# First layer norm of a macaron block: centring in halves, and a new order of copies, loads and gating steps

### What does this kernel compute?

```python
def _layernorm(x, axis=-1, eps=1e-5):
    m = jnp.mean(x, axis=axis, keepdims=True)
    v = jnp.var(x, axis=axis, keepdims=True)
    return (x - m) / jnp.sqrt(v + eps)

def _L0_ffn_ref(x, W_base, b_base, W_router, A, B):
    ...
    logits = x_flat @ W_router.T
    probs = jax.nn.softmax(logits, axis=-1)
    topk_probs, topk_idx = jax.lax.top_k(probs, TOP_K)
    topk_probs = topk_probs / jnp.sum(topk_probs, axis=-1, keepdims=True)
    ...
    h = jnp.einsum('nd,erd->ner', x_flat, A)
    hw = h * combine[:, :, None]
    expert_out = jnp.einsum('ner,eor->no', hw, B) * SCALING
    base_out = x_flat @ W_base.T + b_base
    return (base_out + expert_out).reshape(...)

x = x + 0.5 * _L0_ffn_ref(_layernorm(x), ...)
x = x + _L0_attn_ref(_layernorm(x), ...)
x = x + 0.5 * _L0_ffn_ref(_layernorm(x), ...)
```

### What was edited?

A piece is centred by two instructions of half its channels, and its K part and Gram matrix wait for the halves one after the other. The calls of the first layer norm are put in another order: copies of pieces and of weights stand ahead of gating steps in ScalarE's list, the eighth piece's load (`load_piece(7)`) ahead of the low-rank weights', the ninth's copy ahead of the first evictions, and the third tile's gating ends before its last product. ScalarE gets one small copy at the very start.

```diff
@@ piece_mean
-        ctr_tok[i] = xb_free[k] = pr.emit(DVE, lambda v: v.tensor_tensor(
-            xsl(i), resh(xbuf[k], (NC, 128)), msb[j].unsqueeze(1).broadcast_to([128, NC, 128]), ALU.subtract))
+        for hf in range(2):
+            x = resh(xbuf[k], (NC, 128))[:, hf * 16:hf * 16 + 16, :]
+            ctr_h[(i, hf)] = pr.emit(DVE, lambda v, x=x, hf=hf: v.tensor_tensor(
+                xsl(i, hf), x, msb[j].unsqueeze(1).broadcast_to([128, 16, 128]), ALU.subtract))
+        ctr_tok[i] = xb_free[k] = ctr_h[(i, 1)]
@@ piece_gram
-            ws = [ctr_tok[i], b7_free[0]] if c == 0 else []
+            ws = [ctr_h[(i, c // 16)], b7_free[0]] if c % 16 == 0 else []
@@ piece_k
-            ws = [ctr_tok[i], tk[0], bank_free.get(b)] if c == 0 else [tk[1]] if c == 16 else []
+            ws = [ctr_h[(i, 0)], tk[0], bank_free.get(b)] if c == 0 else [ctr_h[(i, 1)], tk[1]] if c == 16 else []
@@ ahead of the first load
+    pr.emit(ACE, lambda a: a.activation(rcol, onesf[:, 0:4], ACT.Copy), [c_set])
@@ first tile and second
     piece_mean(5)
-    gate_b(0)
+    wcast()
+    load_piece(7)
+    load_half(bs_h[:, 0:2048], resh(f1["bb"], (NC, 128))[:, 0:16, :])
+    load_half(bs_h[:, 2048:4096], resh(f1["bb"], (NC, 128))[:, 16:32, :])
+    for n in range(4):
+        f1_load(n)
+    piece_cast(6)
     for i in range(4):
         piece_a(i)
-    wcast()
-    load_half(bs_h[:, 0:2048], resh(f1["bb"], (NC, 128))[:, 0:16, :])
-    load_half(bs_h[:, 2048:4096], resh(f1["bb"], (NC, 128))[:, 16:32, :])
-    load_piece(7)
-    for n in range(4):
-        f1_load(n)
+    gate_b(0)
     gate_a(0)
-    piece_cast(6)
-    piece_k(0, 5)
-    piece_gram(5)
     piece_mean(6)
-    gate_c(0)
+    piece_cast(7)
     load_piece(8)
-    first(2, 0)
-    piece_cast(7)
-    gate_d(0)
     cast_half()
     bb_tok = cast_half()
     hw_tok[0] = (ACE, bb_tok[1])
+    piece_k(0, 5)
+    piece_gram(5)
+    gate_c(0)
+    first(2, 0)
+    gate_d(0)
+    piece_mean(7)
+    load_piece(9)
     piece_k(0, 6)
     piece_gram(6)
-    piece_mean(7)
-    load_piece(9)
+    piece_cast(8)
     for _ in range(3):
         f1_b()
-    piece_cast(8)
+    piece_k(0, 7)
+    piece_gram(7)
     piece_mean(8)
     load_piece(10)
-    piece_k(0, 7)
-    piece_gram(7)
     gate_r(1)
     for i in range(4, 8):
         piece_a(i)
+    piece_cast(9)
     gate_b(1)
     gate_a(1)
-    piece_cast(9)
     first(1, 1)
@@ third tile
     piece_gram(9)
+    for _ in range(3):
+        f1_b()
     piece_mean(11)
     W[3] = wload(wb_h[3])
-    for _ in range(3):
-        f1_b()
     piece_k(0, 10)
...
     gate_r(2)
-    wcast()
     for i in range(8, 12):
         piece_a(i)
     gate_b(2)
     gate_a(2)
+    wcast()
     first(1, 2)
     gate_c(2)
+    gate_d(2)
     first(2, 2)
...
     W[4] = wload(wb_h[4])
+    for _ in range(3):
+        f1_b()
     f1_k(3, 0)
-    gate_d(2)
     wcast()
     W[5] = wload(wb_h[5])
-    for _ in range(3):
-        f1_b()
```

More of the change, by code:

```diff
@@ L639, in build @@
     ctr_tok = {}
+    ctr_h = {}
     ap_tok = {}
```

### Where does the old version spend its time?

One profiled execution on the slowest core, in us unless ns is written; L12 is line 12 of the kernel. 1 busy time (PEld: TensorE's weight loads), 2 busy tenths in 40 slices (PEclk: granted clock), 3 DMA queues, 4 the chain that ended last, 5 costly groups with the idle time before them and its releaser, 6 DMA issues.

```text
span 2434.5 us, 37489 instructions; the slowest of 8 cores (2422.1 to 2434.5 us)
## 1 busy us (share of the span) xinstructions
PE 2303.2 (95%) x13024; PEld 1161.9 (48%) x13256; DVE 1268.4 (52%) x2129; ACT 1012.3 (42%) x1324; POOL 627.4 (26%) x602
## 2 busy tenths in 40 slices
PE   5799999999999979999999999989999998999998
PEld 5584444444444425555555555434444444444444
DVE  4342212212122466666666666578888237556655
ACT  5443222222222316666666666633444343233331
POOL 0113444444442321111111111144555421000000
PEclk8899999999999989999999999999999999999999
DMA  9736554455474873333333333457777897677774
GB/s 311 243 136 211 178 177 163 159 181 186 178 242 151 286 258 104 105 105 105 105 105 105 104 105 105 146 208 256 264 255 264 295 304 250 226 253 244 246 256 146
DMA packets 115754, 469.83 MB, mean 193 GB/s; under 512 B 13680, under 2 KB 13936, under 8 KB 78192
## 3 DMA queue, kind: packets, MB, share of 16 engines
q1 hardware_dynamic: 97648, 408.69, 50.6%
q0 software_dynamic: 17920, 58.73, 6.1%
HBM read 408.65 MB, written 58.72 MB: 192 GB/s over the span
## 4 chain that ended last, share of the span: by engine, by line
PE 84%; DMA 5%; DVE 3%; issue 2%; DVEq 2%; ACT 2%; SPq 1%; POOL 0%; ACTq 0%; POOLq 0%
PE PS L344 29%; PE PS L570 26%; PE PS L1216 16%; PE PS L1274 4%; PE PS L1255 3%; DVEq L49 2%; DMA arena<-xp 1%; PE PS L684 1%; DMA arena<-x1h 1%; PE PS L426 1%; PE PS L666 1%; DMA arena<-wo 1%; PE PS L359 1%; SPq L44 1%; PE PS L710 1%
## 5 line engine op out<-in xcount | busy, mean ns | idle before, releaser
L344 PE MATMUL PS<-arena 128*128 128x512 bf16 x3605 | 816.0, 381 | 9.9 <-DVE arena L460 5.7
L570 PE MATMUL PS<-arena 128*128 128x512 bf16 x2854 | 638.0, 381 | 14.2 <-DVE arena L466 11.0
L272 ACT ACTIVATE arena<-arena 128x2048 bf16<-128x2048 f32 (+1 forms) x332 | 509.9, 1574 | 309.7 <-DMA arena<-wb 137.9
L344 PEld LDWEIGHTS PS<-arena 128*128 128x128 bf16 x3678 | 360.9, 98 | 442.0 <-issue 18.1
L1216 PE MATMUL PS<-arena 128*128 128x512 bf16 x1963 | 539.9, 379 | 3.6 <-issue 0.2
L570 PEld LDWEIGHTS PS<-arena 128*128 128x128 bf16 x2912 | 285.8, 98 | 358.0 <-issue 17.2
L457 DVE TENSOR_TENSOR PS<-PS,arena 128x512 f32<-128x512 f32 x160 | 111.8, 699 | 493.2 <-PE PS L426 459.5
L481 ACT ACTIVATE arena<-arena 128x512 f32<-128x512 f32 x145 | 91.0, 628 | 566.6 <-DVE arena L460 420.2
L1216 PEld LDWEIGHTS PS<-arena 128*128 128x128 bf16 x2048 | 190.1, 98 | 146.6 <-issue 1.6
L1101 POOL TENSOR_TENSOR arena<-arena 128x512 bf16<-128x512 f32 x64 | 81.0, 1266 | 577.9 <-DVE arena L1288 540.2
L1258 ACT ACTIVATE arena<-PS 128x512 bf16<-128x512 f32 x384 | 214.7, 604 | 27.3 <-PE PS L1255 27.2
(11 more groups left out here) (126 smaller groups left out, 1661.9 us busy)
## 6 DMA issues: line engine op xcount, KB each, us to landing
arena<-wb SPq DMA_DIRECT2D x128, 1024.0 KB, 7.6
arena<-wq SPq DMA_DIRECT2D x64, 1024.0 KB, 5.1
arena<-wo SPq DMA_DIRECT2D x64, 1024.0 KB, 6.8
arena<-xp SPq DMA_DIRECT2D x24, 1024.0 KB, 13.3
arena<-xr SPq DMA_DIRECT2D x96, 256.0 KB, 3.0
x1h<-arena POOLq DMA_DIRECT2D x96, 256.0 KB, 3.7
arena<-x1h SPq DMA_DIRECT2D x48, 512.0 KB, 11.8
arena<-x1h SPq DMA_DIRECT2D x64, 256.0 KB, 4.1
```

The source lines that it names most:

```text
L272: a.activation(d, s, ACT.Copy), ws if j == 0 else [])
L344: tok = pr.emit(PE, lambda t, c=c, b=b, w=w, n=n, fin=fin, r=rhs_t: t.matmul(bank(b), w[c // 16][:, c % 16, :], r[:, c, :], start=(n == 0) ...
L570: tok = pr.emit(PE, lambda q, c=c, last=last: q.matmul(bank(b), w[:, c, :], r[:, c, :], start=(c == 0), stop=last), [bank_free.get(b)] + l ...
```

### How long did it take before?

| what | before |
|---|---|
| time, median of 3 runs | 2439.57 us (2438.27 to 2441.22) |
| profiled execution, its own time / span | 2436.0 us / 2434.5 us |
| TensorE busy in the span | 2303.2 us (95%) |
| VectorE / ScalarE / GpSimd busy | 1268.4 / 1012.3 / 627.4 us |
| TensorE busy and granted clock in 60 to 80 us | 19.40 us, 1.00 |
| in 80 to 100 us | 16.26 us, 0.83 |
| in 100 to 120 us | 8.06 us, 0.77 |
| in 120 to 140 us | 19.44 us, 0.89 |
| in 200 to 220 us | 15.85 us, 0.91 |
| share of the DMA engines in 20 to 60 / 60 to 80 / 100 to 120 us | 1.00, 0.99 / 0.70 / 0.77 |

### What happened to the run time?

Faster: a run takes 0.74% less time than it did.

The changed kernel takes 2423.99 us (median of five runs; the kernel before took 2441.22 beside it). The ratio is 0.9926, 95% interval 0.991 to 0.9942, so it is faster by 18 us (0.0074 of 2441.22), with 14 to 22 us in the interval. Runs in which one die was granted a lower clock (two of these five) are left out of the ratios, and the last two experiments, on a chip where pairs of cores often fell to a clock of about 0.97 and took some 20 us longer, give times only from runs without such a pair, and trace figures only from cores at full clock up to the 13th eviction.

A forecast was written before the change was run, and what follows sets the result against it. TensorE was taken to set the end. Winning 18.8 us at the seventh to ninth pieces and 4.9 at the third tile, less 2 to 3 given back, gave 2439.6 - 21.5 = 2418 us, range 2410 to 2428.

The forecast's parts named there:

- what the third tile wins: Third tile's evictions, holding a bank 3.0 us with a slow stretch behind: earlier gating and evictions win 4.9 us.
- what is given back: Seventh mean directly behind a matmul ScalarE must read, twelfth piece's centring behind three evictions on VectorE: 2 to 3 us lost.
- the order around the eighth and ninth pieces: Ninth piece's mean waits 12.40 us for ScalarE's copy; earlier centring and copy remove nearly all of it.
- The first sum: Seventh and ninth pieces' waits and slow TensorE stretches behind them: 12.4 + 2.8 + 1.9 + 1.7 = 18.8 us won.
- The centring in halves: Pieces centred in halves of about 2.2 us (half of 4.43): trims waits but shortens no transfer.
- The strongest way to slower: Eighth piece's earlier load shares transfers, copies arrive late, ScalarE's gating stops TensorE longer: 2446 us; slower by over 0.2% given 0.04.
- time won on TensorE's list reaches the end: Behind the first layer norm TensorE's instructions stand nearly back to back, so time won before that should reach the end.

The follow-up runs named there:

- the last two experiments: Whole centring in the changed kernel: 2417.76 and 2418.67 us; ninth piece's copy alone moved ahead of three evictions in the kernel before: 2429.75 us.

### Why was the prediction right, and where it was off?

The forecast was 2418 us, 21.5 us faster; measured were 2424.0 us, 18 us faster. The mechanism was the one forecast; two of its terms were too small, what the third tile wins and, by more, what is given back. In the trace the terms come to 18.8 us won by the end of the second tile's router product, 5.5 us given back by the third's, and 5.9 us won again by the 13th eviction of the first feed-forward layer: 19.2 us there.

**The main cause is the order around the eighth and ninth pieces.** Before, TensorE stood still for 12.40 us at the ninth piece's mean, and then ran its matmuls in 3.57 us that take 1.95 at the full clock. The bf16 copy which that mean reads could not start before the eighth piece was centred, and stood behind three evictions' squares in ScalarE's list. With that order alone put into the kernel before, 13.0 us go, in the trace (end of the second tile's router product at 120.7 and not 133.7 us) and in the time (2423.72 us beside 2436.69). With the copy alone moved ahead of the evictions 6.3 us go and a wait of 6.53 us remains, so the two causes of the wait were about equal. The second of them was removed by two moves that were not tried apart: centring the eighth piece earlier (its mean is read at 101.7 and not 105.4 us, mean of the cores), and giving TensorE that piece's K part and Gram matrix to do meanwhile.

**The first sum came out to the tenth, in part by luck.** For the waits at the seventh and the ninth piece and the lower clock behind them 18.8 us were forecast: 12.4 and 2.8 us of wait, and what two stretches at the lower clock had cost (8.79 us against 6.85 for the same matmuls, and half of 3.57). At the end of the second tile's router product the changed kernel is 18.8 us ahead (133.7 against 114.9, mean of the cores). But its parts were off both ways: the order around the ninth piece, 14.1 of the sum, won 13.0 by itself, which leaves 5.8 and not 4.7 for the seventh piece and the other moves, which were not run by themselves. The changed kernel also spent 0.5 us more before the sixth piece's mean and still waits 0.93 us at the seventh's, while small waits of 0.75 and 0.55 us that the sum left out are gone. And the 8.79 us were read from the slowest core; on six of the eight that product took 6.86 to 7.48 us, because the lower clock fell mostly on the matmuls ahead of it. The product behind the seventh piece now takes 6.85 us.

**The third tile's part was sized too low.** For ending that tile's gating earlier and putting its evictions ahead of the next weight tile 4.9 us were forecast, from a wait of 3.0 us and a slow stretch behind it. With that part alone in the kernel before, the stretch from the third tile's router product to the 13th eviction went from 51.4 to 45.5 us, and the time from 2436.69 to 2430.01 us. TensorE had also waited 1.05 us for ScalarE's copy of the gating's result, which the sum did not take in; that wait is gone too, and its size fits the difference. Both waits in the timeline before:

```profile
202.12 0.81 PE L426 MATMUL PS<-arena 128*128 128x512 bf16 x3 [1.05 <-ACT arena L420]
...
205.98 8.75 PE L344 MATMUL PS<-arena 128*128 128x512 bf16 x32 [3.05 <-DVE arena L460]
```

**The term that was mis-sized is what is given back**: 2 to 3 us were forecast, for the seventh piece's mean directly behind the matmul whose result ScalarE reads, and for the twelfth piece's centring behind three evictions. The first came to 0.93 us. The second alone cost about twice what was allowed for both: from the second tile's router product to the third's the changed kernel takes 49.3 us, against 43.8 before. With those evictions put back behind the twelfth piece's mean, and nothing else, it takes 43.0, no wait but that of 0.9 us is left to TensorE from 60 to 230 us, and the kernel runs in 2412.92 us, a ratio of 0.9899 and not 0.9926. The estimate had only counted the evictions in VectorE's list. Two things came on top. The evictions start GpSimd's additions, one of which then stands between the halves: the halves ended 5.86 us after they began and not 4.50. And behind its two waits (1.86 and 2.22 us) TensorE again ran at the lower clock: 16 matmuls in 1.87 us after the second wait, 1.05 us after the first. The rows of the changed kernel, granted clock 0.91 from 140 to 160 us and 1.00 in the stretches beside it (columns of the view by windows: stretch, its length, busy us and instructions of TensorE, its weight loads, VectorE, ScalarE, GpSimd, then TensorE's clock, the share of the DMA engines, GB/s):

```profile
120.00:140.00 20.00, 19.95 (x224) 14.44 (x224) 10.86 (x13) 10.27 (x11) 0.00 (x0) 1.00 0.67 225
140.00:160.00 20.00, 15.86 (x247) 15.27 (x246) 11.60 (x11) 5.51 (x7) 12.60 (x9) 0.91 0.34 94
160.00:180.00 20.00, 19.89 (x143) 11.30 (x143) 3.35 (x16) 7.14 (x9) 0.00 (x0) 1.00 0.58 197
```

**The centring in halves, named first in the change, carries little**: with whole centring in the changed kernel, the stretch from the sixth piece's mean to the 13th eviction is 1.4 us longer in the trace (137.5 us against 136.1). Where the wait was, at the twelfth piece, the whole centring even ended sooner after it began (4.72 us against 5.86), since GpSimd's addition had to wait for all of it.

**The strongest way to slower, that the earlier load of the eighth piece would bring the copies late, did not come about**, nor was the earlier load what helped. With the load put back behind the low-rank weights the kernel is as fast (ratio 0.9924 against 0.9926): ScalarE waits up to 2.50 us for the eighth piece, and TensorE not at all for it.

**That time won on TensorE's list reaches the end is borne out**: the 19.2 us won by the 13th eviction are 19.2 at the 96th, 600 us later. In the two profiled executions the mean of the cores at the end is 14.7 us apart, but such a mean differs from one run to the next, from 2412.5 to 2418.3 us in three runs of the changed kernel, so this shows no loss in the later stages. Where one chip gave several runs of each kernel, the win arrives nearly whole: with the evictions put back, 25.8 us at the 96th eviction in the trace and 25.2 us at the end (2430.4 against 2405.2 us, means of the cores over ten and three runs).

### What carries over to other kernels?

When an engine waits, look for everything that the instruction it waits for stood behind: here its buffer and its place in a list each held it for some 6 us, and taking away one of them wins half. Put work that the busiest engine needs next ahead of evictions in the lists of the helping engines, and check after each such move where the evictions went, since they carry the work of a third engine with them. In these kernels a stall of TensorE cost more than its length wherever the granted clock fell behind it.

### What did the runs show of the hardware?

VectorE's centring and GpSimd's additions took turns. An addition of 128 x 512 takes 1.28 us alone; begun 0.95 us after a centring of two halves had begun, it ends after 2.77 us, between the halves, and the halves take 5.86 us and not 4.50; beside a whole centring it takes 4.90 us, and the centring 4.72. So splitting VectorE's instruction let GpSimd in, and made the two halves end 1.36 us later, about the length of one addition.

The Trainium skill, page SBUF — State Buffer, in its table of terms, says of the port pair that VectorE and GpSimd share that the lock is held for the full instruction and that the loser fully blocks. The rows above agree, in that the additions of 2.77 and 4.90 us end 1.1 us after the first half or the whole centring ends, close to the 1.28 us that an addition takes alone.

From 60 to 230 us the kernel before was granted the lower of TensorE's two clocks (0.50 of full speed, 1.2 GHz) in three stretches on every core, one behind each of the places where TensorE stood still: on its slowest core from 90.2 to 97.0, from 110.7 to 124.3 and from 206.2 to 209.6 us. The changed kernel had one such stretch on every core, behind the twelfth piece (151.7 to 155.1 us on its slowest), and with the evictions put back there was none.

What that cost, and what TensorE did before: 3.57 us for 32 matmuls that take 1.95 us at the full clock, after a wait of 12.40 us, and the same 3.57 us after one of 6.53 us; 3.21 us after one of 4.01; 8.79 us for a product that takes 6.85, after waits of 2.78 and 0.75 us. The 0.93 us wait in the changed kernel, with no other near it, was followed by matmuls at the full clock (1.95 us).
